# Layer 0 of a two-layer attention and feed-forward kernel: value products read out ahead of the second exponentials on ScalarE; masks ahead of reciprocals and output additions on VectorE

**Profiler page.** One profiled execution on the slowest core, in us unless ns is written; L12 is line 12 of the kernel. 1 busy time (PEld: TensorE's weight loads), 2 busy tenths in 40 slices (PEclk: granted clock), 3 DMA queues, 4 the chain that ended last, 5 costly groups with the idle time before them and its releaser, 6 DMA issues.

```text
span 1696.9 us, 26516 instructions
## 1 busy us (share of the span) xinstructions
PE 1597.2 (94%) x8810; PEld 1370.8 (81%) x8810; DVE 1163.2 (69%) x2017; ACT 842.2 (50%) x2154; POOL 656.1 (39%) x443
## 2 busy tenths in 40 slices
PE   4799999999999997988999999999999999999977
PEld 3688888888887886767888888898888988888854
DVE  7678787888878786775655556555565556665577
ACT  4646565565656554324445444454445444454432
POOL 3434344443434324843333242332424333242323
PEclk9899999999999998988999999999999999999977
DMA  5101011110101002011011111101111010111001
GB/s 188 38 13 51 25 37 37 37 37 25 49 25 37 25 14 68 13 53 39 27 53 37 42 40 39 53 28 51 40 39 52 26 53 30 49 40 39 25 1 50
DMA packets 27139, 68.92 MB, mean 41 GB/s; under 512 B 4224, under 2 KB 9920, under 8 KB 27104
## 3 DMA queue, kind: packets, MB, share of 16 engines
q1 hardware_dynamic: 26816, 68.29, 12.0%
q10 hardware_dynamic: 288, 0.20, 0.0%
HBM read 66.37 MB, written 2.10 MB: 40 GB/s over the span
## 4 chain that ended last, share of the span: by engine, by line
PE 53%; DVE 3%; POOL 3%; ACT 1%; issue 0%; DVEq 0%
PE ring L918 21%; PE ring L933 11%; PE ring L945 10%; PE ring L1018 2%; PE scores L971 2%; PE turned L999 2%; PE ring L1189 1%; PE ring L1020 1%; PE scores L973 1%; PE ring L1211 0%; PE ring L1264 0%; POOL prod L1880 0%; DVE xT_lo L1309 0%; POOL PVO L1885 0%; DVE prod L1350 0%
## 5 line engine op out<-in xcount | busy, mean ns | idle before, releaser
L711 ACT ACTIVATE probs<-probs,nmax 128x128 f32<-128x128 f32 x512 | 199.5, 391 | 344.4 <-DVE nmax L1450 344.3
L1790 POOL TENSOR_TENSOR probs<-probs,rsum 128x512 f32<-128x512 f32 x128 | 133.2, 1040 | 567.6 <-DVE rsum L1460 453.8
L945 PE MATMUL ring<-wO_hi,PVO 128*128 128x512 f32 x1024 | 326.5, 392 | 0.0
L945 PEld LDWEIGHTS ring<-wO_hi,PVO 128*128 128x128 f32 x1024 | 192.3, 188 | 43.6 <-DVE PVO L1390 2.8
L1466 DVE TENSOR_TENSOR xs<-ring,xs 128x512 f32<-128x512 f32 x256 | 170.3, 685 | 62.7 <-PE ring L945 61.3
L945 PE MATMUL ring<-wO_lo,PVO 128*128 128x512 f32 x512 | 199.5, 390 | 0.0
L933 PE MATMUL ring<-wKV_hi,cT_hi 128*128 128x256 f32 x512 | 149.7, 292 | 0.0
L933 PE MATMUL ring<-wKV_hi,cT_lo 128*128 128x256 f32 x512 | 145.5, 284 | 0.0
L933 PE MATMUL ring<-wKV_lo,cT_hi 128*128 128x256 f32 x512 | 145.3, 284 | 0.0
L971 PE MATMUL scores<-KT,QT_hi 128*128 128x256 f32 x512 | 129.9, 331 | 15.8 <-DVE QT_lo L1419 8.4
L1779 POOL TENSOR_TENSOR wO_lo<-raw,wO_hi 128x1024 fp32r<-128x1024 f32 x33 | 79.0, 2393 | 150.2 <-ACT wO_hi L655 150.2
(11 more groups left out here) (260 smaller groups left out, 4234.4 us busy)
## 6 DMA issues: line engine op xcount, KB each, us to landing
raw<-in_stream SPq DMA_DIRECT2D x111, 512.0 KB, 3.2
xs<-in_x SPq DMA_DIRECT2D x2, 1024.0 KB, 9.3
table<-in_position_bias SPq DMA_DIRECT2D x32, 64.0 KB, 1.7
out<-xs SPq DMA_DIRECT2D x8, 256.0 KB, 2.1
rot<-in_ctx_t SPq DMA_DIRECT2D x1, 512.0 KB, 7.8
prod<-in_ctx_t SPq DMA_DIRECT2D x1, 512.0 KB, 8.6
neg<-in_ctx_t SPq DMA_DIRECT2D x1, 512.0 KB, 9.1
raw<-in_ctx_t SPq DMA_DIRECT2D x1, 512.0 KB, 9.9
```

The costliest lines, as they stand in the source:

```text
L711: ins = act.activation(p, p, ACT.Exp, bias=nmax[:, u, t:t + 1], accum_out=ssum[:, u, t:t + 1])
L945: mm = pe.matmul(bank[:], OT[a][:, h, b * S:(b + 1) * S], W["O"][e][:, h * D:(h + 1) * D], start=(h == 0 and k == 0), stop=(h == 1 and k = ...
L1790: pool.tensor_tensor(p, p, rsum[:, u, :].rearrange("p (b a) -> p b a", a=1).to_broadcast([128, 4, S]), ALU.mult).then_inc(p_ready, 1)
```

**Old kernel.**

| what | value |
|---|---|
| time, median of 3 runs | 1699.92 us (1698.54 to 1703.05) |
| the profiled execution: its own time, span | 1698.68 us, 1696.9 us |
| busy share: PE, PEld, DVE, ACT, POOL | 94%, 81%, 69%, 50%, 39% |
| mean granted TensorE clock | 0.972 of full |
| layer 0's loop of equal iterations, 200 to 275 us: PE, DVE, ACT, POOL busy of 75 us | 72.76, 61.12, 44.79, 33.02 us |
| one output addition on VectorE (L1466, 128x512) | 685 ns |
| all idle time of PE ahead of the products of L1039 in both layers, by the last releaser | 23.8 us (DVE L1390), 4.9 us (DVE L1472), 9.3 us (issue) |

**Reference program.**

```python
# x: (8, 128, 512), ctx: (8, 128, 512); 32 query heads, 8 key/value heads, head size 128, float32
def _L0_xattn_ref(query, key, value, mask, wq, wk, wv, wo):
    q = rope((query @ wq).reshape(bs, s, 32, 128).transpose(0, 2, 1, 3))
    k = rope((key @ wk).reshape(bs, s, 8, 128).transpose(0, 2, 1, 3))
    v = (value @ wv).reshape(bs, s, 8, 128).transpose(0, 2, 1, 3)
    scores = jnp.einsum('bhgqd,bhkd->bhgqk', q.reshape(bs, 8, 4, s, 128), k) / sqrt(128)
    w = jax.nn.softmax(jnp.where(mask[:, None, None], scores, -1e9), axis=-1)
    out = jnp.einsum('bhgqk,bhkd->bhgqd', w, v)            # merged to (bs, s, 4096)
    return out @ wo

x = x + _L0_xattn_ref(_layernorm(x), ctx, ctx, mask, wq, wk, wv, wo)
x = x + _L0_ffn_ref(_layernorm(x), ...)
x = x + _L1_xattn_ref(_layernorm(x), ctx, ...)
x = x + _L1_ffn_ref(x, ...)
```

**Modification.** The change is in the token list of layer 0 only; no instruction is added or taken away. The value products of a step (PV, and W, the turned values) now stand before E and N of the second half, where they stood behind them. N of the first half moves behind M of the second. The addition of an output unit becomes a token of its own (J), so that the additions of the last units of a step can stand behind the next step's first mask (`late`); in the last iteration they stand behind the second mask or the last reciprocal. In the first iteration at `j` = 2, the first two PV units also move behind the second query projection.

```diff
@@ -51,9 +51,13 @@
     def steps(self, j, kind):
+        def added(units):
+            return [("J", unit[0], 0) for unit in units]
+
+        pv1, o1, o0 = tagged("PV", 1, 4), tagged("O", 1, B), tagged("O", 0, B)
         if kind == "end":
-            return [] if j else ([("I", "O1", 0), ("L", 3, 0), ("L", 3, 1)] + [("PV", 1, n) for n in range(4)]
-                                 + [("O", 1, b) for b in range(B)])
+            out = [t for unit in o1 for t in unit + added([unit])]
+            return [] if j else [("I", "O1", 0), ("L", 3, 0), ("L", 3, 1)] + pv1[0] + pv1[1] + pv1[2] + pv1[3] + out
...
-        head = s[0] + m[0] + low + e[0] + n[0]
-        start = head + q[0] + s[1] + m[1] + d[0] + e[1] + n[1]
         end = t[0] + t[1]
         v, own, w = tagged("V", 0), tagged("V", 1), tagged("W", 0)
+        late = {1: o1[2:4], 2: o1[6:8], 3: o0[2:4]}.get(j, [])
+        late = [] if opening and j < 3 else added(late)
+        head = s[0] + m[0] + late + low + e[0]
+        start = head + q[0] + s[1] + m[1] + n[0] + d[0]
+        ends = e[1] + n[1]
         if j == 0:
...
-            return (item["O1"] + start + pv[0] + pv[1] + q[1] + d[1] + a[0] + pv[2] + pv[3] + h[0]
-                    + a[1] + o[0] + h[1] + o[1] + o[2] + o[3] + item["QA"] + end)
+            return (item["O1"] + start + pv1[0] + pv1[1] + ends + q[1] + d[1] + a[0] + pv1[2] + pv1[3] + h[0] + a[1]
+                    + o1[0] + added(o1[0:1]) + h[1] + o1[1] + added(o1[1:2]) + o1[2] + o1[3] + item["QA"] + end)
         if j == 1:
...
-            return (item["KV"] + start + w[0] + w[1] + q[1] + d[1] + a[0] + o[4] + h[0]
-                    + a[1] + o[5] + h[1] + o[6] + o[7] + end)
-        o = tagged("O", 0, B)
+            return (item["KV"] + start + w[0] + w[1] + ends + q[1] + d[1] + a[0] + o1[4] + added(o1[4:5]) + h[0]
+                    + a[1] + o1[5] + added(o1[5:6]) + h[1] + o1[6] + o1[7] + end)
         if j == 2:
             pv = tagged("PV", 0, 4)
-            turned_values = w[0] + w[1] if opening else []
-            return (item["O0"] + start + turned_values + pv[0] + pv[1] + q[1] + d[1] + a[0] + pv[2] + pv[3] + h[0]
-                    + a[1] + o[0] + h[1] + o[1] + o[2] + o[3] + end)
+            if opening:
+                before, between = w[0] + w[1] + ends, pv[0] + pv[1]
+            else:
+                before, between = pv[0] + pv[1] + ends, []
+            return (item["O0"] + start + before + q[1] + d[1] + between + a[0] + pv[2] + pv[3] + h[0] + a[1]
+                    + o0[0] + added(o0[0:1]) + h[1] + o0[1] + added(o0[1:2]) + o0[2] + o0[3] + end)
         if closing:
-            return head + o[4] + o[5] + s[1] + m[1] + e[1] + n[1] + o[6] + o[7] + end
+            return (head + o0[4] + o0[5] + s[1] + m[1] + n[0] + added(o0[4:6]) + ends + o0[6] + o0[7] + added(o0[6:8])
+                    + end)
...
-        return (item["QB"] + start + q[1] + d[1] + a[0] + h[0] + a[1] + h[1]
+        return (item["QB"] + start + ends + q[1] + d[1] + a[0] + h[0] + a[1] + h[1]
                 + p[0] + pd[0] + p[1] + pd[1] + pa[0] + v[0] + ph[0] + pa[1] + v[1] + ph[1]
-                + o[4] + o[5] + o[6] + o[7] + end)
+                + o0[4] + o0[5] + o0[6] + o0[7] + added(o0[4:8]) + end)
...
@@ -1491,7 +1499,8 @@          # VectorE's walk over the tokens
-                        elif unit[0] == "O":
+                        elif unit[0] == "J" or unit[0] == "O" and layer is L1:
+                            unit = unit[1] if unit[0] == "J" else unit
                             final = layer.kind(i) == "end" if layer is L0 else last
```

More of the change, by code:

```diff
@@ L68, in steps @@
+        ends = e[1] + n[1]
         if j == 0:
-            pv, o = tagged("PV", 1, 4), tagged("O", 1, B)
             if opening:
-                return start + q[1] + d[1] + a[0] + own[0] + h[0] + a[1] + h[1] + item["QA"] + end
-            return (item["O1"] + start + pv[0] + pv[1] + q[1] + d[1] + a[0] + pv[2] + pv[3] + h[0]
-                    + a[1] + o[0] + h[1] + o[1] + o[2] + o[3] + item["QA"] + end)
+                return start + ends + q[1] + d[1] + a[0] + own[0] + h[0] + a[1] + h[1] + item["QA"] + end
+            return (item["O1"] + start + pv1[0] + pv1[1] + ends + q[1] + d[1] + a[0] + pv1[2] + pv1[3] + h[0] + a[1]
+                    + o1[0] + added(o1[0:1]) + h[1] + o1[1] + added(o1[1:2]) + o1[2] + o1[3] + item["QA"] + end)
@@ L74, in steps @@
         if j == 1:
-            o = tagged("O", 1, B)
             if opening:
-                return start + q[1] + d[1] + a[0] + own[1] + h[0] + a[1] + h[1] + item["KV"] + end
-            return (item["KV"] + start + w[0] + w[1] + q[1] + d[1] + a[0] + o[4] + h[0]
-                    + a[1] + o[5] + h[1] + o[6] + o[7] + end)
-        o = tagged("O", 0, B)
+                return start + ends + q[1] + d[1] + a[0] + own[1] + h[0] + a[1] + h[1] + item["KV"] + end
+            return (item["KV"] + start + w[0] + w[1] + ends + q[1] + d[1] + a[0] + o1[4] + added(o1[4:5]) + h[0]
+                    + a[1] + o1[5] + added(o1[5:6]) + h[1] + o1[6] + o1[7] + end)
```

**After the run.** The kernel now needs 1.5% less time.

The kernel after the change takes 1674.27 us (median of 4 runs, 1674.23 to 1674.33) against 1699.48 us (1698.54 to 1703.05): ratio 0.9852, 95% interval 0.9838 to 0.9866, so 25.2 us or 1.5% faster. The profiled execution took 1674.29 us over a span of 1672.5 us.

What follows compares the result with a forecast made beforehand. TensorE was taken as the bound in layer 0, busy 72.8 of every 75 us. Gains of 10.5 + 6 + 1 + 1 = 18.5 us, less 1 us for new waits, led to 1682 us, within 1675 to 1692.

Steps and rivals of the forecast that it cites:

- The wait for the low part of the first product: Layer 0, last value product of a step: TensorE's 14 waits for VectorE's low part of the first go, 10.5 us.
- The first iteration: TensorE's one 4.9 us wait for the turned values and about 1.6 us of low clock behind it go nearly whole: 6 us.
- The mask ahead of the additions: Second scores' 7 waits for the first mask, 3.7 us, end, but additions then precede the low parts: a third counted, 1 us.
- new waits: Layer 0: waits that take the place of those removed, 1 us taken off the sum.
- The end of the layer: End of layer 0: of 3.7 us waiting for the normalised probabilities, the earlier mask wins about 1 us.
- The strongest way to a slower kernel: Two late additions (1.3 us) delay low parts in three steps of seven iterations: 27 us lost, 1709 us; slower 0.04.

**Why the direction was right and the forecast gain too small.**

The kernel took 1674.3 us, 25 us less than before, where 1682 us and 18 us were forecast. The main cause of the 25 us is the place of the value products and turned values ahead of the second exponentials on ScalarE. With that part alone the kernel took 1672.1 us (ratio to the kernel before 0.9847, 0.983 to 0.9863), as fast as the whole change (0.9852, 0.9838 to 0.9866). With everything else and without it, the kernel took 1694.0 us, 5 us less than before. The two gains, 27 and 5 us, are more than 25 together, mainly because either part alone ends the wait of the second scores for the first mask. ScalarE had idled 1.08 us ahead of the second exponentials, for the maximum; it now reads the finished products out in that time. VectorE gets them to make the low parts while the exponentials run, and the ring's bank is free before TensorE comes to it.

The step of the forecast that failed is the price of the waits for the low part: 10.5 us, their listed idle time, where the removed stops measured 14.9 us. The rest of the miss is about 3 us of low clock ahead of the first iteration's wait, which the forecast left out and which can't be put down to the change.

Point by point:

- **The wait for the low part of the first product.** Forecast: 14 waits with 10.5 us of idle time go. They went, but they were worth more. In a middle iteration, by the starts of the units around them, from the value products to the transposes behind the output units that follow, the two places gained 1.35 and 0.78 us, against 1.07 and 0.44 us of listed idle time: 2.13 us for each of seven iterations, 14.9 us in all. The mistake was to price a stop at its idle time alone. Before the change the third and fourth products took 0.87 and 0.98 us with the gap between them; run as one block they took 1.60 us, 0.25 us less than the two together. Each of these stops cost 0.3 us more than its row of waits says. Not all of that reaches every kernel: with the products first and the turned values of step 1 put back, both stops were gone and the mask's wait was there, and an iteration was 1.68 us shorter than before, not 2.13, as the output block behind the first stop took about 0.4 us longer (5.92 against 5.55 us). The Trainium skill, "TensorE: Matmul & The Clock Gate", section "Step-by-step: what each phase is for", says that back to back the drain of one matmul overlaps the fill of the next, and that an isolated one can't hide it; by that rule a stop leaves one drain bare, and the 1.60 us against 0.87 + 0.98 us agree with it in sign. The profile models the ends of matmuls, so the split between idle and busy is rough; the gains of 1.35 and 0.78 us are from starts.
- **The first iteration.** Forecast: 4.9 us of waiting and 1.6 us of low clock behind it, 6 us together. With the first iteration alone reordered the kernel won 6.6 us (1692.7 against 1699.2 us; 3.6 to 7.8 us by the interval), and in its profile the stretch from the first iteration's turned values to the second's took 60.02 us instead of 65.79, 5.8 us less. So this term was right. The wait itself fell by 4.4 us (4.9 to 0.5), which leaves 1.4 us for the clock part: in the two profiled kernels that have the wait of 4.9 us the granted clock is 0.69 and 0.66 from 85 to 90 us, in the six that lack it 1.00. What the forecast left out is the low clock ahead of that wait, 0.60 and 0.72 from 70 to 80 us before the change and 1.00 after it. The same matmuls there took 7.50 us before and 4.73 us after, 2.8 us of the 3.5 us that the profiled execution had won when it came to the turned values; the other 0.7 us were won just ahead of them, between the transposes at 67.6 us and the next scores (3.99 against 3.30 us). The low clock ahead of the wait can't be put down to the change: with the whole change and the low parts ahead of the late additions the same stretch shows 0.66 and 1.00, with only the products and turned values first it shows 1.00 and 1.00 with the same 2.5 us wait at 71 us as before the change. It differs between executions, and one profile for each kernel doesn't say how often.
- **The mask ahead of the additions.** Forecast: a third of 3.7 us is won, as the additions then delay the low parts, and 1 us is taken off for new waits, so about nothing. The net of the whole change in this place is nothing: the second scores gained 0.68 us in an iteration, and the turned values and the products behind them lost 0.67 us and 0.05 us. That the late additions end the mask's wait was right: with the products and turned values left behind and the additions late, it was gone. What the forecast missed is that the wait also goes without touching mask or additions, because the turned values of step 1, read out early, start VectorE's queue 0.92 us sooner. With them put back alone the wait of 0.5 us returned in all seven iterations and an iteration grew from 72.98 to 73.93 us. Beside the early readout the late additions then only cost, by the length of the iteration: with the additions in place an iteration took 72.8 us against 73.53 us, and with the low parts merely put ahead of the late additions 72.76 us. Two additions, 1.28 us on VectorE, stood in front of what TensorE needed next. So the net of nothing came out as forecast partly by luck.
- **The end of the layer.** Forecast 1 us. The wait for the normalised probabilities fell from 3.5 us to two of 1.4 and 1.2 us, and a new wait of 0.9 us for the low part of an output weight took most of the difference back. Of the 2.8 us gained in the last stretch about 1.8 us are that iteration's own products, 1.0 us is the end.
- **The strongest way to a slower kernel** was that the late additions hold TensorE up for their full 1.3 us at three places. They do hold it up, but for far less: waits of 0.33 and 0.39 us as listed (0.23 us of the second was there before), 0.75 us of an iteration by the two kernels without them in the way, about 5 us in the layer.

The sum in measured terms: 14.9 us for the low parts' waits, 6 us for the first iteration's wait and its clock, about 3 us for the low clock ahead of it, about nothing for mask against additions, 1 us at the end of the layer; 25 us. The forecast had 10.5, 6, nothing and 1. So 4.4 us were missed by pricing stops at their idle time, and about 3 us by the clock ahead of the first iteration's wait.

What is lost again was not forecast and is not settled. The two kernels whose additions don't stand ahead of the low parts end layer 0 4 to 6 us sooner than the kernel after the change and finish within 2 us of it (1672.4 and 1672.8 against 1674.3 us), and the intervals of their ratios overlap with its own; so no gain of theirs is shown in the whole time. From the first product of the feed-forward stage to the end of the span their profiled executions take 1037.4 us, and so does that of the kernel with the products behind; the five others take 1031.8 to 1033.1 us. In the kernel with the low parts ahead of the additions, 1.4 of the 4.3 us go in the 65 us behind the layer (clock 0.77, 0.72 and 0.83 from 625 to 655 us, against 1.00, 0.66 and 1.00 after the change) and 2.8 us in the last 70 us of the kernel (a mean clock of 0.75 over 27 us against 0.86 over 25 us). Whether the time at which layer 0 ends decides this, or chance does, wasn't tried.

**What to carry to other kernels.**

When every engine walks one list, put a readout that other engines wait for into the idle time ahead of work that nobody waits for soon, and look at both queues behind it: here 1.05 us of ScalarE's work, moved by one place, took away waits that the profile had put down to VectorE, one of them in the next step. Before an operation is put off, ask what stands behind it in its queue; the additions were free to wait, but their new place was in front of the low parts. And price a stop of TensorE in a full stream above its listed idle time, by comparing the starts of the units around it.

**What the hardware showed beside this.**

Two stops of TensorE, of 0.44 and 1.07 us, cost 0.34 and 0.28 us more than their idle time. The granted clock was at half of full speed (1.2 of 2.4 GHz) behind a stop of 4.9 us in both kernels that had it (0.50 in each microsecond from 85 to 88 us in the kernel before), and a stop of 2.0 to 2.5 us near 71 us was met by a low clock in five profiled executions (0.60, 0.66, 0.84, 0.71, 0.66 from 70 to 75 us) and by none in three. VectorE worked off its queue in order in all timelines read here: a swap of two neighbouring groups in its list, nothing else, took two waits of TensorE away. The Trainium skill states the same in "PSUM — Partial Sum Buffer", section "Engine vs sequencer instructions": the queues of ScalarE, VectorE and GpSimd are strictly first in, first out; the timelines here agree with it.
